# Cross-attention with a routed expert block: the four remainder keys scored inside the loop as column tiles, the key preparation regrouped

## What was changed

The remainder is scored after step 14's first exp, as four column tiles of 32 output partitions (two pairs of heads each, 128 rows in all), and exp'd in the loop. The shift rows of the queries are zero in the bounded case, and nothing splits or loads them; the bound behind the flag takes in the key bias. The cast of each chunk's second part is on ACT, and DVE's third part follows later. SP issues the context's loads, POOL adds the output bias to x, there are five key buffers and not eight, which lie where the later step buffers are (step 2 waits for the stores), and the mask row goes through DRAM, so that there are fewer transfers.

```diff
-KRW = REST_ROWS + 2 * REST
+R_A1, R_A3, R_MASK, R_A2 = 0, PARTS * HEAD, (PARTS + 1) * HEAD, (PARTS + 1) * HEAD + 1
+R_SHIFT = R_A2 + 2 * HEAD
+ROWS = R_SHIFT + PARTS
+REST_W = 32
+REST_STEP = 14
...
-        krest = sb("krest", [P, PAIRS * KRW], BF16)
-        vrest = sb("vrest", [REST_ROWS, HEADS, VW])
-        rest_block = sb("rest_block", [REST_ROWS, HEADS])
-        probs_rest = sb("probs_rest", [REST_ROWS, QUERIES])
+        krest = sb("krest", [P, PAIRS * REST_W], BF16)
+        vrest = sb("vrest", [P, HEADS, VW])
+        rest_block = sb("rest_block", [P, HEADS])
+        probs_rest = sb("probs_rest", [P, QUERIES])
         ones_sb = sb("ones_sb", [PARTS, KEYS // 4], BF16)
-        zeros_sb = sb("zeros_sb", [HALF - ROWS, QUERIES], BF16)
+        zeros_sb = sb("zeros_sb", [HALF - R_SHIFT, QUERIES], BF16)
...
-        KEY_BUFS = 8
-        kpart = probs[:, 6 * QUERIES:12 * QUERIES].bitcast(BF16).rearrange("p (k a n) -> p k a n", k=KEY_BUFS, a=PARTS)
-        bias_part = wdown[0:HEADS].rearrange("h e u d -> h (e u d)").bitcast(BF16)[:, 0:PARTS * QUERIES].rearrange(
-            "h (a n) -> h a n", a=PARTS)
+        kpart = probs[:, 12 * QUERIES:16 * QUERIES].bitcast(BF16)[:, 0:KEY_BUFS * PARTS * BANK].rearrange(
+            "p (k a n) -> p k a n", k=KEY_BUFS, a=PARTS)
...
-            for dst, src in ((con[:], consts), (wts[:], weights), (col[:], cols), (bo_b[:], bo.partition_broadcast(P)),
-                             (rest_block[:], consts[0:2 * REST_ROWS:2, C_BLOCK:C_BLOCK + HEADS])):
-                sp.dma_start(dst, src).then_inc(small_loaded, 16)
+            ct = dram_tiles(ctx)
+            def load_context(g):
+                sp.dma_start(ctx_in[:, g * STAT_T:(g + 1) * STAT_T, :],
+                             ct[:, g * STAT_T:(g + 1) * STAT_T, :]).then_inc(ctx_loaded[g], 16)
+            sp.dma_start(col[:], cols).then_inc(small_loaded, 16)
+            sp.dma_start(con[:], consts).then_inc(small_loaded, 16)
+            load_context(0)
+            sp.dma_start(wts[:], weights).then_inc(small_loaded, 16)
+            load_context(1)
             sp.dma_start(mask_u8[:], mask).then_inc(mask_loaded, 16)
+            load_context(2)
+            load_context(3)
+            sp.dma_start(bo_b[:], bo.partition_broadcast(P)).then_inc(small_loaded, 16)
+            sp.wait_ge(fills_set, 3)
+            for j in range(4):
+                sp.dma_start(rest_block[32 * j:32 * j + 16, :],
+                             consts[32 * j:32 * j + 32:2, C_BLOCK:C_BLOCK + HEADS]).then_inc(rest_block_loaded, 16)
...
+                sp.wait_ge(mask_stored, 16)
                 for hh in range(2):
                     at = HALF * hh + R_MASK
-                    for s in range(2):
-                        sp.dma_start(kaug[at:at + 1, s, 0:TILES * P], mask_row[0:TILES, :]).then_inc(fixed_rows, 16)
-                        sp.dma_start(kaug[at:at + 1, s, TILES * P:KEYS], mask_row[TILES:TILES + 1, 0:REST])\
-                          .then_inc(fixed_rows, 16)
+                    sp.dma_start(kaug[at:at + 1, :, :], mask_dram[:, :, 0:KEYS].to_broadcast([1, 2, KEYS]))\
+                      .then_inc(fixed_rows, 16)
...
+            sp.wait_ge(mask_ready, 1)
+            sp.dma_start(mask_dram[0, 0].rearrange("(t p) -> t p", p=P), mask_row[:]).then_inc(mask_stored, 16)
             sp.wait_ge(qpart_ready, 1)
             sp.dma_start(qparts_dram.rearrange("a f n -> f a n"), qpart).then_inc(qparts_stored, 16)
             store_keys(0)
+            load_mask()
             store_keys(1)
             load_queries(0)
             store_keys(2)
             store_keys(3)
             load_queries(1)
-            store_keys(4)
+            for i in range(4, 7):
+                store_keys(i)
             load_run(0)
-            store_keys(5)
-            sp.wait_ge(bias_split, 1)
-            load_shift(bias_part, bias_shift_loaded)
-            store_keys(6)
-            store_keys(7)
-            store_keys(8)
+            for i in range(7, 11):
+                store_keys(i)
             load_run(1)
-            for i in range(9, CHUNKS):
+            for i in range(11, CHUNKS):
...
+            pool.wait_ge(bo_ready, 1)
+            pool.wait_ge(zq_ready, QC)
+            pool.tensor_tensor(x_in[:], x_in[:], bo_b[:].unsqueeze(1).to_broadcast([P, QT, DIM]), ALU.add)\
+                .then_inc(bo_added, 1)
...
-            ct = dram_tiles(ctx)
-            for g in range(STAT_GROUPS):
-                act.dma_start(ctx_in[:, g * STAT_T:(g + 1) * STAT_T, :],
-                              ct[:, g * STAT_T:(g + 1) * STAT_T, :]).then_inc(ctx_loaded[g], 16)
+            act.preload_act_table(ACT.Sqrt)
...
+            def second_part(i):
+                n = len(chunk_tiles(i)) * P
+                act.wait_ge(rest_taken, i + 1)
+                nc.scalar.activation(kpart[:, i % KEY_BUFS, 1, 0:n], rest[:, i % 2, 0:n], ACT.Copy).then_inc(part2_ready, 1)
...
             deviations(3, STAT_T, STAT_T, eps_ln, 1.0)
             affine(1)
             evacuate(0)
+            affine(2)
+            second_part(0)
+            evacuate(1)
             deviations(4, 2 * STAT_T, STAT_T, eps_ln, 1.0)
-            affine(2)
-            evacuate(1)
-            deviations(5, 3 * STAT_T, STAT_T, eps_ln, 1.0)
             for i in range(3, CHUNKS):
                 affine(i)
+                second_part(i - 2)
                 evacuate(i - 1)
+                if i == 4:
+                    deviations(5, 3 * STAT_T, STAT_T, eps_ln, 1.0)
+            second_part(CHUNKS - 2)
             evacuate(CHUNKS - 1)
+            second_part(CHUNKS - 1)
...
-            act.wait_ge(rest_scored, 1)
-            nc.scalar.activation(probs_rest[:].rearrange("p (c n) -> p c n", c=QC), banks[0:REST_ROWS, 5:7, :], ACT.Exp,
-                                 scale=EXP_SCALE).then_inc(rest_done, 1)
...
+                if g == REST_STEP:
+                    act.wait_ge(rest_scored, 1)
+                    nc.scalar.activation(probs_rest[:].rearrange("p (c n) -> p c n", c=QC), banks[:, 0:QC, :], ACT.Exp,
+                                         scale=EXP_SCALE).then_inc(rest_done, 1)
...
-                if i:
-                    dve.wait_ge(parts_made, i)
-                nc.vector.scalar_tensor_tensor(rest[:, 0:n], banks[:, 2 + b, 0:n], C("bk"), kpart[:, k, 0, 0:n],
+                if i >= 2:
+                    dve.wait_ge(parts_made, i - 1)
+                nc.vector.scalar_tensor_tensor(rest[:, b, 0:n], banks[:, 2 + b, 0:n], C("bk"), kpart[:, k, 0, 0:n],
                                                ALU.add, ALU.subtract).then_inc(rest_taken, 1)
-                dve.wait_ge(rest_taken, i + 1)
-                nc.vector.tensor_copy(kpart[:, k, 1, 0:n], rest[:, 0:n]).then_inc(part2_ready, 1)
+            def third_part(i):
+                b, k, n = i % 2, i % KEY_BUFS, len(chunk_tiles(i)) * P
                 dve.wait_ge(part2_ready, i + 1)
-                nc.vector.tensor_tensor(kpart[:, k, 2, 0:n], rest[:, 0:n], kpart[:, k, 1, 0:n], ALU.subtract)\
+                nc.vector.tensor_tensor(kpart[:, k, 2, 0:n], rest[:, b, 0:n], kpart[:, k, 1, 0:n], ALU.subtract)\
                   .then_inc(parts_made, 1)
...
+            nc.vector.tensor_scalar(a_w[:], W(W_K), C("cn_w"), ROOT, ALU.mult, ALU.mult).then_inc(a_ready, 1)
+            key_stats(1)
+            key_scales(1)
+            dve.wait_ge(kb_summed, 1)
+            nc.vector.tensor_copy(kb_row[:], banks[0:1, 5, 0:DIM]).then_inc(kb_ready, 1)
...
+            split_chunk(0)
+            key_stats(2)
+            key_scales(2)
+            third_part(0)
+            split_chunk(1)
...
+            third_part(2)
+            split_chunk(3)
+            third_part(3)
+            split_chunk(4)
...
-            dve.wait_ge(bias_taken, 1)
-            chain(nc.vector.tensor_copy(bias_part[:, 0, :], bias_shift))
-            chain(nc.vector.tensor_tensor(bias_rest, bias_shift, bias_part[:, 0, :], ALU.subtract))
-            split_chunk(4)
-            chain(nc.vector.tensor_copy(bias_part[:, 1, :], bias_rest))
-            nc.vector.tensor_tensor(bias_part[:, 2, :], bias_rest, bias_part[:, 1, :], ALU.subtract)\
-              .then_inc(bias_split, 1)
-            split_chunk(5)
+            third_part(6)
...
+                                    half_range * abs(half_range) * (KAPPA / SCALE) ** 2 / 2, None, ALU.is_le)\
               .then_inc(flag_ready, 1)
-            split_chunk(6)
-            dve.wait_ge(bo_ready, 1)
-            chain(nc.vector.tensor_tensor(x_in[:], x_in[:], bo_b[:].unsqueeze(1).to_broadcast([P, QT, DIM]), ALU.add))
-            split_chunk(7)
-            nc.vector.memset(banks[:, 7, :], 0.0).then_inc(sums_cleared, 1)
-            for i in range(8, CHUNKS):
+            for i in range(9, CHUNKS):
+                third_part(i - 1)
                 split_chunk(i)
+            third_part(CHUNKS - 1)
...
-                if g == 5:
+                if g == REST_STEP:
...
```

(199 more changed lines are left out.)

3 lines of the change are left out of this document (removed).

## What the kernel has to compute

```python
x = x + cross_attention(layernorm(x), ctx, mask)   # 1024 queries, 6404 keys, DIM 128, 16 heads of 8
#   q = LN(query) @ Wq.T + bq;  k = LN(ctx) @ Wk.T + bk;  v = LN(ctx) @ Wv.T + bv
#   logits = (q * 8**-0.5) . k, -inf where the key is masked;  softmax over keys;  attn @ v;  @ Wo.T + bo
x = x + moe(layernorm(x))                          # rms norm, router over 8 experts, top 2, hidden 256
#   u, gate = split(x @ w_up[e].T);  down = (u * silu(gate)) @ w_down[e].T;  weighted sum + skip
```

## Where the time went without the edit

| what | value |
|---|---|
| time, median of three | 919.61 us (917.08 to 924.34) |
| the profiled execution's own time | 920.65 us |
| its span | 918.9 us |
| mean granted PE clock | 0.964 |
| PE busy | 810.3 us (88%) |
| DVE busy | 781.7 us (85%) |
| ACT busy | 713.6 us (78%) |
| POOL busy | 35.8 us (4%) |

### Profiler output for the unedited kernel

The page is one execution under the profiler, slowest core; times in us unless marked ns, Lnnn a source line. Parts: engine busy times, 40 slices in busy tenths (PEclk is TensorE's granted clock), DMA queues, the critical chain, the costliest instruction groups (busy, mean ns, idle before and its releaser), DMA issues.

```text
span 918.9 us, 13929 instructions
## 1 busy us (share of the span) xinstructions
PE 810.3 (88%) x5549; PEld 207.4 (23%) x5549; DVE 781.7 (85%) x1590; ACT 713.6 (78%) x524; POOL 35.8 (4%) x59
## 2 busy tenths in 40 slices
PE   2781499999999999999999999999999999869998
PEld 1450111111111111111111111111111111145665
DVE  4992189999999999999999999999999999975444
ACT  1361289999999999999999999998999899812221
POOL 3470000000000000000000000000000000000000
PEclk9996579999999999999999999999999999988999
DMA  9564300010001000100010010001000001000100
GB/s 184 117 146 136 107 35 1 1 35 23 1 2 49 9 1 1 58 1 1 18 42 1 2 35 24 1 1 54 5 1 1 5 1 42 1 0 13 34 23 23
DMA packets 23276, 28.43 MB, mean 31 GB/s; under 512 B 4767, under 2 KB 18819, under 8 KB 22415
## 3 DMA queue, kind: packets, MB, share of 16 engines
q1 hardware_dynamic: 16495, 24.18, 9.1%
q10 hardware_dynamic: 6720, 3.41, 2.2%
HBM read 19.95 MB, written 6.90 MB: 29 GB/s over the span
## 4 chain that ended last, share of the span: by engine, by line
DVE 36%; PE 29%; ACT 28%; DMA 2%; issue 2%; SPq 2%; ACTq 2%; DVEq 0%
DVE ctx_in L813 15%; ACT probs L590 14%; ACT probs L585 11%; PE banks L1095 9%; PE banks L1065 7%; DVE ctx_in L796 6%; DVE probs L818 4%; PE banks L1210 3%; PE banks L1202 3%; PE banks L1204 3%; DVE ctx_in L802 2%; DVE ctx_in L807 2%; DMA kparts_dram<-probs 2%; ACT probs L578 2%; ACTq L517 2%
## 5 line engine op out<-in xcount | busy, mean ns | idle before, releaser
L1095 PE MATMUL banks<-probs,v_all 128*9 128x512 f32 x3200 | 419.3, 598 | 4.2 <-DVE ctx_in L842 2.4
L585 ACT ACTIVATE probs<-banks 128x2048 f32<-128x2048 f32 x200 | 374.9, 1875 | 0.0
L813 DVE SCALAR_TENSOR_TENSOR ctx_in<-ctx_in 128x512 f32<-128x512 f32 x501 | 343.1, 685 | 4.6
L590 ACT ACTIVATE probs<-banks 128x1536 f32<-128x1536 f32 x200 | 290.4, 1452 | 33.7 <-PE banks L1065 26.1
L1065 PE MATMUL banks<-qaug,kaug 52*128 52x512 bf16 x1600 | 274.7, 388 | 40.0 <-ACT probs L590 12.1
L796 DVE TENSOR_SCALAR ctx_in<-banks 128x512 int32<-128x512 f32 x167 | 114.6, 686 | 60.8 <-PE banks L1065 60.5
L1065 PEld LDWEIGHTS banks<-qaug,kaug 52*128 52x128 bf16 x1600 | 61.6, 94 | 444.9 <-ACT probs L590 184.9
L818 DVE SCALAR_TENSOR_TENSOR probs<-ctx_in 128x512 f32<-128x512 f32 x167 | 113.8, 682 | 0.0
L1095 PEld LDWEIGHTS banks<-probs,v_all 128*9 128x9 f32 x3200 | 48.6, 88 | 139.8 <-issue 122.1
L802 DVE TENSOR_SCALAR ctx_in<-ctx_in 128x512 int32<-128x512 int32 x167 | 69.9, 419 | 0.0
L807 DVE TENSOR_SCALAR ctx_in<-ctx_in 128x512 int32<-128x512 int32 x167 | 69.7, 418 | 0.0
(11 more groups left out here) (138 smaller groups left out, 303.3 us busy)
## 6 DMA issues: line engine op xcount, KB each, us to landing
kparts_dram<-probs SPq DMA_DIRECT2D x12, 384.0 KB, 8.2
kaug<-kparts_dram SPq DMA_DIRECT2D x14, 300.2 KB
ctx_in<-ctx ACTq DMA_DIRECT2D x4, 832.0 KB, 19.4
kaug<-kparts_dram SPq DMA_DIRECT2D x14, 200.1 KB
nT<-w_up SPq DMA_DIRECT2D x8, 256.0 KB, 2.7
qaug<-qparts_dram SPq DMA_DIRECT2D x12, 128.0 KB
kaug<-kparts_dram SPq DMA_DIRECT2D x14, 100.1 KB
wdown<-w_down SPq DMA_DIRECT2D x1, 1024.0 KB, 8.6
```

What stands on the lines that cost most here:

```text
L585: nc.scalar.activation(probs_a[g % 4].rearrange("p (b n) -> p b n", n=BANK), banks[:, 0:4, :], ACT.Exp, scale=EXP_SCALE).then_inc(a_done, 1)
L590: nc.scalar.activation(probs_b[g % 4][:, 0:3 * BANK].rearrange("p (b n) -> p b n", n=BANK), banks[:, 4:7, :], ACT.Exp, scale=EXP_SCALE).th ...
L813: nc.vector.scalar_tensor_tensor(poly[k % 2], frac[k % 2] if first else poly[k % 2], EXP_D[d], frac[k % 2], ALU.add, ALU.mult).then_inc(vc ...
L1095: return nc.tensor.matmul(banks[32 * unit:32 * unit + VW, 7, :], v_all[:, tile, 2 * u + unit // QC, :], unit_probs, start=first, stop=Fals ...
```

## Expected

The prediction took the path ahead of the loop, with PE's 25.1 us idle for the remainder keys, as the bound. Loop start, clock and bubble summed as 919.6 - 41 - 4 + 4 = 879 us, range 868 to 894.

## On the chip

The kernel now needs 2.5% less time.

| | before | after |
|---|---|---|
| time, median, beside each other | 918.35 us | 897.20 us (896.56 to 897.73) |
| ratio to before | | 0.975, interval 0.971 to 0.980 |
| span of the profiled execution | 918.9 us | 895.4 us |
| first exp of the loop starts | 109.9 us | 85.3 us |

The kernel is 2.5% faster; the prediction had 879 us, 868 to 894. The span fell by 23.5 us, and the loop starts 24.6 us earlier, so the gain lies where the prediction put it. But that start was to be at 69 us.

A forecast was written before the change was run, and what follows sets the result against it.

The forecast's parts named there:

- I put the loop's start at 69 us: Ahead of the attention loop: the loop starts at 69 us instead of 109.9, so 41 us are gone.
- the casts, the shift rows and the x addition: On DVE ahead of the loop: 13 casts of 0.47 us, the shift rows' splitting and x addition go, together about 12 us.
- The query path starts some 4 us earlier: Ahead of the loop: SP issues the context, which held ACT until 15.2 us, so the query path starts some 4 us earlier.
- Five key buffers for eight, the crowded SP queue and the wait for all stores before step 2: Ahead of the loop and step 2: these, with a store of 7.4 us, give some gain back; no total size given.
- Without the idle, PE should keep its clock: another 4 us: Loop steps up to the third: 15.4 us at half clock become 11.6 us at full clock, another 4 us gained.
- Inside the loop a bubble of 4 us: Remainder inside the loop: 16 matmuls about 3.3 us, exp 1 us, two handovers, less what the running exp hides: 4 us lost.
- The strongest way to slower: Ahead of the loop: the new bound fails, scoring every head beforehand takes 970 us, for about 1,850 us; slower: 0.02.

## Review

### Why the prediction was right in its direction and wrong in its size

The main cause of the outcome is that the four remainder keys left the path ahead of the loop. Before, PE idled 25.1 us for their loads and then spent 6.6 us on them, with ACT waiting; with their scoring alone put back, the changed kernel took 917.5 us and not 897.2, no different from the kernel before (ratio 1.001, 0.998 to 1.004). That the change is faster because of this was right. The prediction's sum took 41 us off for an earlier start of the loop and 4 us for a clock that stays high, and added 4 us for a bubble inside the loop. The sum, 919.6 - 41 - 4 + 4 = 879 us, missed in all three of these terms.

- **"I put the loop's start at 69 us" was the step that failed.** The loop's first exp stood at 85.3 us, which is 16.3 us of the miss. The kernel before had its first scores done at 77.2 us, so the forecast needed some 8 us off the preparation, and the first scores came 8.0 us later instead. The prediction looked at DVE's work and counted the casts, the shift rows and the x addition taken off it; that happened (DVE busy 50.2 us from 20 to 80 us, then 36.5 us). What the cast gave is not clear of noise: with it back on DVE the loop started 4.1 us later in its trace, and the kernel took 901.0 us against 897.2. But the preparation still ended 6 us later, because the same change brought two new waits that the prediction put at nothing. The output bias is issued last of the small loads, behind the whole context, and PE, ACT and DVE all wait for the small loads together: PE's first instruction started at 19.1 us, 10.7 before, and DVE idled 4.4 us. And the matmul that counts the mask stands in PE's order ahead of a chunk's transposes, while DVE reaches its part late: PE idled 6.4 us. With the output bias counted apart and the mask count one chunk later, which shortened its wait to 3.8 us, the kernel took 888.2 us and the loop started at 74.8 us.
- **"The query path starts some 4 us earlier" failed by the wait for the output bias.** ACT was free at once, as said (its first standard deviation at 7.7 us, 16.6 before), but PE was not: the scaled queries were ready at 25.8 us, 24.9 before. With the output bias counted apart they were ready at 19.8 us, 5.1 us before the old time, so the step holds for a kernel without that wait.
- **Five key buffers for eight, the crowded SP queue and the wait for all stores before step 2** were named as giving some back, and ACT did wait 7.2 us for stores. But the buffers and the queue were not what limited the start: eight buffers alone left the time at 897.2 us, as the wait passed on to the loads from DRAM (9.8 us) and to step 2 (3.5 us), and moving the mask row out of the stores' way left the loop's start where it was. PE waited for no store ahead of step 2 in the changed kernel. With the bias counted apart and the mask count later, more buffers and the moved mask row together brought the loop from 74.8 to 71.3 us and the time to 884.1 us. That is near the 69 us of the prediction, but only after all four edits.
- **"Without the idle, PE should keep its clock: another 4 us" failed entirely.** From the first exp to the second exp of the fourth step it took 15.5 us, 15.4 before, where the prediction reckoned 11.6 at full clock; the granted clock was 0.51 from 80 to 95 us. Moving the remainder took away a 25.1 us idle, but between the last projection and the first scores PE still idles 6.5 us (4.8 before), and the clock was at 1.2 GHz when the scores began. Even the kernel before had fallen to it there, ahead of its long idle: its four first scores took 1.04 us, and four take 0.61 us in the fast steps.
- **"Inside the loop a bubble of 4 us" was mis-sized.** One step became 5.69 us long, 2.4 us more than its neighbours. The prediction priced 16 matmuls at 3.3 us from rows of matmuls without column tiles; as column tiles they took 1.05 us.

Together: 879 + 16.3 + 4 - 1.6 = 897.7 us, against 897.2 measured. These terms come from one trace of each kernel, so part of that closeness is luck.

The strongest way to slower, that the new bound fails and the program scores every head beforehand for about 970 us, did not come about: no execution of the changed kernel took over 898 us. One execution of the kernel before, among thirteen beside the first experiments, took 1,872.7 us, some 955 us over their median. That is near the branch's price, but it left no trace, so whether it took the branch, and why, is open.

What stays open: the 6.5 us between the last projection and the first scores. DVE has taken the last chunk at 80.3 us, and PE scores 3.9 us later, where it was 2.5 us before; PE reads the flag and branches there, and no run took that apart. Nor did a run take the two new waits apart. An estimate from the traces of the kernel with both shortened: up to the matmul that counts the mask, where DVE's work gains only by the output bias, it is 5.9 us ahead of the changed kernel (32.0 and 37.9 us). At the store of the mask row, which comes next, it is 10.6 us ahead (34.2 and 44.8 us), and so it is, at 10.5 us, at the loop's start. That would make about 6 us for the output bias and 4.7 us for the place of the mask count.

### What to carry to other kernels

When a wait is taken off the path, look next at what stands ahead of it, because the gain is measured from there: the loop could start no sooner than the preparation let it. A change that reorders loads on a queue has to be read from each engine's first wait: one small transfer placed last, and counted with the others, can hold an engine that needs none of its bytes. And relieving the busiest engine of a pipeline brings something only if its order of work doesn't at the same time make another engine wait.

### What the runs showed of the hardware

Sixteen matmuls of 128 x 512, each into its own 32 output partitions in turn (column tiles), took 1.90 us at half clock with the remainder put back ahead of the loop. In the kernel before, sixteen with 64 output partitions and no column tiles took 6.6 us, also at half clock: 3.5 times as long. At full clock, inside the loop, the column tiles took 1.05 us, 66 ns for each, though each is listed with 379 ns, so they overlap. The Trainium skill, "TensorE: Matmul & The Clock Gate", section "Measured speedup vs the span model", gives 2.38 times for three column tiles of M = 32 and N = 512. No run here has three tiles; the 3.5 times of these traces for four is in line with it.

The step at which the full clock came back differed from kernel to kernel, one trace of each. The loop had three steps of 4.54 or 4.55 us ahead of the first of 3.26 in the kernel before and in the changed one, two with the cast back on DVE and with the output bias counted apart, and one with the mask row moved and with the remainder put back. With the mask row moved, the loop began at the same time as in the changed kernel (85.2 and 85.3 us), so two slow steps fewer make 2.6 us. Two kernels whose loops start together can so differ by some microseconds:

```profile
80.00:95.00 15.00, 8.73 (x42) 1.50 (x44) 7.23 (x14) 9.79 (x8) 0.00 (x0) 0.66 0.30 97
95.00:110.00 15.00, 13.56 (x102) 2.19 (x98) 14.85 (x28) 14.66 (x11) 0.00 (x0) 1.00 0.35 113
```

These are the two stretches of the kernel with the mask row moved; the changed kernel's, shown with its profile above, have 0.51 and 0.80 for the granted clock.
